# Finishing stage of a perceiver kernel: another order of the steps of neighbouring token groups, with other PSUM banks

### Which function is being tuned?

```python
# _L0_xattn_ref, end of the cross attention (a2_*), then its MLP
x_out = x + o @ li1_w + li1_b
h = gelu(_ln(x_out, ln3_g, ln3_b) @ li2_w + li2_b)
x = x_out + h @ li3_w + li3_b
...
# _L0_attn_ref, on _layernorm(x); 16 heads of 8
Q, K, V = lin(x, Wq, bq), lin(x, Wk1, bk1), lin(x, Wv, bv)
Wacc = cumsum(einsum('blhd,blhe->blhde', K, V), axis=1)
O1 = einsum('blhd,blhde->blhe', Q, Wacc)
E = V_raw[:, 1:] - O1[:, :-1]
k2 = sigmoid(z * 0.02); q2 = -leaky_relu(-Q[:, :-1] / sqrt(Dh), 0.02)
WE = cumsum(einsum('blhd,blhe->blhde', k2, E), axis=1)
O2 = einsum('blhd,blhde->blhe', q2, WE)
x = x + lin(O1 + O2, Wp, bp)
...
# _L0_ffn_ref, on _layernorm(x)
shared_out = silu(h @ sw1.T) @ sw2.T
gate = one_hot(argmax(probs)) * max(probs)          # 8 experts, hidden 256
x = x + shared_out + einsum('ebtd,bte->btd', expert_outputs, gate)
```

### What was edited?

The body of the program now interleaves three groups' work in another way. While the running sums of group x are formed, the front half of group x+1 (`proj`, `keep`, both norms, `hid`, `mlp`, `qkvz`) is put between them, and the experts of group x-1 too; the front half of group 0 stands ahead of the loop. Each `down` e comes behind the `up` products of about three later experts where it came behind those of one or two, and the routing's later steps, now a step `gate` of their own, come behind the second sum. The sums get banks 4 and 5 (HALVES) and the front half banks 2 and 3 (RING), where both had shared 4 and 5; the experts use banks 0 and 1 (`up` 0 to 9 all the one bank UP, but for the last group) and, once a group's sums are read, 4 and 5 too. The last two norms of a group get their own tiles and semaphores (`late_norms`, m0, mT), hT shares its tile with nT, hT_parts is doubled, and the residual is added in place in x0.

```diff
...
-        hT = sb("hT", [P, GN])
-        hT_parts = sb("hT_parts", [P, 2, GN], F16)
+        mT = sb("mT", [P, GN])
+        hT = nT
+        hT_parts = sb("hT_parts", [P, 2, 2, GN], F16)
...
+        m0 = w["inverse"].spread.rearrange("p (i c) -> p i c", i=GT)
...
-        norms = Norms(nc, sb, var_ready, rstd_ready, 3, "f")
-        TURNS = 4
+        norms = Norms(nc, sb, var_ready, rstd_ready, 2, "f")
+        late_norms = Norms(nc, sb, late_var_ready, late_rstd_ready, 1, "g")
...
-        RING, SUMS, TURN = 4, 6, 7
+        UP, DOWN, RING, HALVES, SUMS, TURN = 0, 1, 2, 4, 6, 7
...
-        up = lambda *ns: [("up", n) for n in ns]
-        down = lambda e: [("down", e)]
-        several = lambda kind, *ns: [(kind, n) for n in range(*ns)]
-        halves = lambda *ns: [("sum", n, h) for n in range(*ns) for h in range(2)]
...
-        OPENING = several("proj", GT) + [("keep",)] + T1 + T2
-        late = lambda e: [("late", e)]
-        BODY = [("moments", 0)] + late(6) + [("apply", 0)] + late(7) + [("turn", 0), ("logits",)] + several("hid", FT) + late(8) + [("mlp",)]
-        BODY += [("moments", 1)] + several("proj", GT) + [("apply", 1), ("keep",), ("turn", 1), ("next",)]
-        BODY += several("qkvz", GT) + up(0, 1) + [("prev",)] + up(2, 3)
-        BODY += halves(0, 1) + up(4, 5) + halves(1, 2) + up(6, 7) + halves(2, 3) + down(0) + halves(3, 4) + up(8, 9) + halves(4, 5) + down(1)
-        BODY += halves(5, 6) + up(10, 11) + halves(6, 7) + down(2) + halves(7, 8) + [("y",)] + up(12, 13) + [("turn", 2)]
-        BODY += down(3) + [("lin",), ("moments", 2)] + up(14, 15) + down(4) + [("apply", 2)] + up(16, 17)
-        BODY += [("turn", 3), ("low",)] + down(5)
-        TAIL = late(6) + late(7) + [("logits",)] + late(8) + up(0, 1, 2, 3)
+        up = lambda *ns: [("up", -1, n) for n in ns]
+        down = lambda e: [("down", -1, e)]
+        this = lambda kind, *arg: [(kind, 0) + arg]
+        then = lambda kind, *arg: [(kind, 1) + arg]
+        halves = lambda n: [("sum", 0, n, h) for h in range(2)]
...
+        several = lambda kind, *ns: [(kind, 1, n) for n in ns]
+        FRONT = several("proj", *range(GT)) + then("keep") + T1 + T2 + then("moments", 0) + then("power", 0) + then("added") + then("apply", 0)
+        FRONT += then("turn", 0) + several("hid", *range(FT)) + then("mlp") + then("moments", 1) + then("power", 1) + then("apply", 1)
+        FRONT += then("turn", 1) + then("next") + several("qkvz", *range(GT))
+        gate = [("gate", -1)]
+        FIRST = this("prev") + halves(0) + several("proj", 0, 1) + halves(1) + several("proj", 2, 3) + halves(2) + then("keep") + then("moments", 0)
+        FIRST += then("added") + halves(3) + then("power", 0) + then("apply", 0) + halves(4) + then("turn", 0) + several("hid", 0, 1)
+        FIRST += halves(5) + several("hid", 2, 3) + halves(6) + then("mlp") + halves(7) + this("y") + then("moments", 1) + this("turn", 2)
+        FIRST += then("power", 1) + this("lin") + then("apply", 1) + then("turn", 1) + this("moments", 2) + this("power", 2)
+        FIRST += several("qkvz", *range(GT)) + this("apply", 2) + then("next") + this("turn", 3) + this("low")
+        BODY = this("prev") + [("logits", -1)] + halves(0) + then("proj", 0) + up(0) + halves(1) + then("proj", 1) + gate + up(1)
+        BODY += halves(2) + then("added") + then("proj", 2) + up(2) + halves(3) + then("proj", 3) + up(3)
+        BODY += halves(4) + then("keep") + then("moments", 0) + up(4) + down(0) + up(5) + halves(5) + then("power", 0) + up(6) + down(1) + then("apply", 0) + up(7)
+        BODY += halves(6) + up(8) + down(2) + up(9) + halves(7) + then("turn", 0) + down(3) + several("hid", 0, 1) + this("y") + down(4)
+        BODY += several("hid", 2, 3) + this("turn", 2) + up(10) + then("mlp") + up(11) + this("lin") + then("moments", 1) + then("power", 1)
+        BODY += up(12) + down(5) + then("apply", 1) + up(13) + this("moments", 2) + this("power", 2) + then("turn", 1) + down(6) + up(14)
+        BODY += several("qkvz", 0, 1) + up(15) + this("apply", 2) + several("qkvz", 2, 3) + then("next") + this("turn", 3) + down(7) + this("low")
+        BODY += up(16, 17) + down(8)
+        TAIL = [("logits", -1)] + up(0, 1) + gate + up(2, 3)
...
         def program():
...
-            for step in OPENING:
-                yield step[0], 0, None, step[1:]
+            for kind, at, *arg in FRONT:
+                yield kind, 0, arg
             for x in range(GROUPS):
-                for kind, *arg in BODY:
-                    if kind == "late":
-                        if x >= 2:
-                            yield "down", None, x - 2, arg
-                    elif kind in AHEAD:
-                        if x < GROUPS - 1:
-                            yield kind, x + 1, None, arg
-                    elif kind not in EXPERTS or x:
-                        yield kind, x, x - 1, arg
-            for kind, *arg in TAIL:
-                if kind == "late":
-                    yield "down", None, GROUPS - 2, arg
-                else:
-                    yield kind, None, GROUPS - 1, arg
+                for kind, at, *arg in BODY if x else FIRST:
+                    if 0 <= x + at < GROUPS:
+                        yield kind, x + at, arg
+            for kind, at, *arg in TAIL:
+                yield kind, GROUPS - 1, arg
+
+        def up_bank(y, n):
+            return UP if n % 2 or (n < 10 and y < GROUPS - 1) else HALVES + 1
+
+        def down_bank(y, e):
+            return HALVES if e % 2 == 0 and (e > 2 or y == GROUPS - 1) else DOWN
+
+        def turn_bank(done):
+            return (UP, DOWN, HALVES, HALVES + 1)[done % 4]
...
+                        elif kind == "apply" and n < 2:
+                            if n == 1:
+                                dve.wait_ge(turned, x * 2 + 1)
+                            elif x:
+                                dve.wait_ge(shifted_up, x)
...
+                        elif kind == "apply":
+                            dve.wait_ge(late_turned, x * 2 + 1)
+                            late_norms.apply(dve, x, 0, m0, xo).then_inc(late_ready, 1)
...
                         elif kind == "turn":
-                            pe.wait_ge(norm_ready, x * TURNS + (n + 1))
+                            if n < 2:
+                                pe.wait_ge(norm_ready, x * 2 + (n + 1))
+                                if x:
+                                    pe.wait_ge(q2_ready, x)
+                                    pe.wait_ge(mT_ready, (x - 1) * 2 + n)
+                            else:
+                                pe.wait_ge(late_ready, x * 2 + (n - 1))
+                                if x < GROUPS - 1:
+                                    pe.wait_ge(nT_ready, x * 2 + n + 1)
...
+                            elif x >= 2:
+                                pe.wait_ge(acc_done, (x - 1) * NX + 2)
+                                pe.wait_ge(up_ready, (x - 1) * 2 * NX)
+                            else:
+                                pe.wait_ge(w_placed, 8)
                             tri = w["upto"] if n < GT else w["before"]
-                            nc.tensor.matmul(ps[:, RING + half, :], tri[:, :], pairs[:, n % 2, 512 * half:512 * half + 512],
+                            nc.tensor.matmul(ps[:, HALVES + half, :], tri[:, :], pairs[:, n % 2, 512 * half:512 * half + 512],
...
+                                pe.wait_ge(logits_shifted, y + 1)
...
+                            elif up_bank(y, n) == up_bank(y, n - 1):
+                                pe.wait_ge(up_ready, y * 2 * NX + n)
+                            elif n >= 2:
+                                pe.wait_ge(up_ready, y * 2 * NX + (n - 1))
+                            if up_bank(y, n) != UP:
+                                pe.wait_ge(sums_read, min(y + 2, GROUPS) * 4 * GT)
...
+                                last = nc.tensor.matmul(ps[:, up_bank(y, n), :], w["t1T"][:, n, :], hT_parts[:, y % 2, part, :], start=(part == 0), stop=(part == 1))
...
-                                pe.wait_ge(w_placed, 8)
+                            alone = n == 0 or down_bank(y, n) == down_bank(y, n - 1)
+                            pe.wait_ge(acc_done, y * NX + (n + 2 if alone else n + 1))
+                            if down_bank(y, n) != DOWN:
+                                pe.wait_ge(sums_read, min(y + 2, GROUPS) * 4 * GT)
...
```

More of the change, by code:

```diff
@@ L1550, in finish_tokens @@
         x0 = sb("x0", [P, GT, C])
-        added = sb("added", [P, GT, C])
         xo2 = sb("xo2", [P, 2, GT, C])
@@ new lines, in finish_tokens @@
+        T1 = [("t1", 0, q, q) for q in range(3)]
+        T2 = [("t2", 0, q, q + 3) for q in range(5)]
+        several = lambda kind, *ns: [(kind, 1, n) for n in ns]
+        FRONT = several("proj", *range(GT)) + then("keep") + T1 + T2 + then("moments", 0) + then("power", 0) + then("added") + then("apply", 0)
```

(96 more changed lines are left out.)

36 lines of the change are left out of this document (18 added, 18 removed).

### Where does the old version spend its time?

How to read it: one execution, slowest core, us unless ns; L and a number is a source line. 1 busy time by engine, 2 the same in 40 slices (tenths; PEclk the granted TensorE clock), 3 DMA queues, 4 the chain that set the end, 5 groups by cost and what they waited for, 6 DMA issues and landing times. The chain is left out here.

```text
span 1613.1 us, 26195 instructions
## 1 busy us (share of the span) xinstructions
PE 1432.4 (89%) x10361; PEld 694.8 (43%) x10361; DVE 1062.5 (66%) x2094; ACT 726.4 (45%) x872; POOL 562.7 (35%) x449
## 2 busy tenths in 40 slices
PE   4687776598999999999999999999999885989798
PEld 3455445233333333333333333333333452566557
DVE  8667878677866666566566576576565047577574
ACT  1445543244455555555555555545554321333334
POOL 5213216233564434434434335335342023314130
PEclk9989888699999999999999999999999897999999
DMA  7000000031021121022022021121120000000000
GB/s 127 1 1 1 0 0 22 29 79 44 25 54 36 33 54 46 23 55 51 18 55 50 25 55 44 29 51 44 29 50 8 21 8 7 1 1 14 7 1 14
DMA packets 75780, 48.84 MB, mean 30 GB/s; under 512 B 39432, under 2 KB 66704, under 8 KB 75664
## 3 DMA queue, kind: packets, MB, share of 16 engines
q1 hardware_dynamic: 73776, 47.23, 12.2%
q10 hardware_dynamic: 1888, 0.01, 0.1%
HBM read 30.04 MB, written 1.18 MB: 19 GB/s over the span
## 5 line engine op out<-in xcount | busy, mean ns | idle before, releaser
L1426 ACT ACTIVATE cross_expd<-banks 128x1024 f32<-128x1024 f32 x384 | 386.7, 1023 | 411.5 <-PE banks L1494 409.8
L1511 PE MATMUL banks<-cross_expd,keys 128*64 128x512 f32 (+1 forms) x1664 | 399.5, 603 | 6.8 <-ACT cross_expd L1426 1.0
L1494 PE MATMUL banks<-ahead_q,ahead_ctx_T 64*128 64x512 f16 x3072 | 388.2, 378 | 4.0 <-DMA ahead_q<-ahead_max_rows 2.0
L1106 DVE TENSOR_REDUCE ahead_part_max<-banks 128x1 f32<-128x512 f32 x256 | 175.7, 686 | 195.2 <-PE banks L1053 194.0
L1494 PEld LDWEIGHTS banks<-ahead_q,ahead_ctx_T 64*128 64x128 f16 x3072 | 152.7, 94 | 154.0 <-DMA ahead_q<-ahead_max_rows 27.5
L1511 PEld LDWEIGHTS banks<-cross_expd,keys 128*64 128x64 f32 (+1 forms) x1664 | 106.8, 136 | 184.7 <-issue 151.1
L1107 DVE TENSOR_REDUCE ahead_part_max<-banks 128x1 f32<-128x512 f32 x256 | 174.1, 680 | 0.0
L957 POOL TENSOR_TENSOR keys<-keys,context_mean 128x832 f32<-128x832 f32 x32 | 50.6, 1581 | 343.7 <-DVE context_mean L990 343.6
L1053 PE MATMUL banks<-ahead_ctx_T,ahead_q 64*128 64x512 f16 (+1 forms) x1024 | 151.6, 331 | 15.8 <-DVE ahead_part_max L1107 11.2
L966 POOL TENSOR_TENSOR context_rstd<-context_var,minus_half 128x13 f32<-128x13 f32 x32 | 77.7, 2427 | 171.9 <-DVE context_var L996 171.8
L1053 PEld LDWEIGHTS banks<-ahead_ctx_T,ahead_q 64*128 64x128 f16 x1024 | 42.6, 94 | 209.7 <-DVE ahead_part_max L1107 102.3
(11 more groups left out here) (255 smaller groups left out, 2011.4 us busy)
## 6 DMA issues: line engine op xcount, KB each, us to landing
ahead_q<-keys SPq DMA_DIRECT2D x120, 128.0 KB, 2.4
keys<-in_ctx SPq DMA_DIRECT2D x32, 384.0 KB
keys<-inverse_rows SPq DMA_DIRECT2D x64, 128.0 KB, 3.0
prep_x<-in_x SPq DMA_DIRECT2D x4, 256.0 KB, 4.3
li_a<-in_L_xattn_a_li_w SPq DMA_DIRECT2D x4, 256.0 KB, 4.2
ahead_q<-ahead_max_rows SPq DMA_DIRECT2D x64, 2.0 KB
attended<-in_L_ffn_expert_w SPq DMA_DIRECT2D x1, 1024.0 KB, 6.9
inverse_den<-attended SPq DMA_DIRECT2D x64, 2.0 KB, 2.0
```

The lines of the kernel that those rows point to most:

```text
L1106: reduce(part_max[:, k, 0:1], bank, AX.X, ALU.max).then_inc(done, 1)
L1426: act.activation(expd[:, e:e + 2, 512 * (j % 2):512 * (j % 2) + 512], two, ACT.Exp, scale=SCORE_SCALE / QUERY_SCALE).then_inc(exp_done, 1)
L1494: last = nc.tensor.matmul(ps[:, SCORE + 2 * k + r, :], ctx_T[rows, slot_of(i), at:at + P], q[rows, slot_of(i), 512 * half:512 * half + 512 ...
L1511: last = nc.tensor.matmul(ps[CY * half:CY * half + CY, SUM, :], ctx_n[0:m, slot_of(i), j, :], expd[0:m, k, 512 * half:512 * half + 512], s ...
```

### How long did it take before?

| what | value |
|---|---|
| time, median of 3 runs | 1613.53 us (1612.11 to 1614.77) |
| the profiled execution: its own time, its span | 1614.86 us, 1613.1 us |
| PE busy over the span | 1432.4 us (89%) |
| DVE busy | 1062.5 us (66%) |
| ACT busy | 726.4 us (45%) |
| POOL busy | 562.7 us (35%) |
| mean granted TensorE clock | 0.956 |

### What happened to the run time?

Change in run time: -0.4%.

The kernel with the change took 1607.26 us (median; 1603.34 to 1613.56) against 1612.94 us before, measured beside each other. The ratio is 0.996, 95% interval 0.9947 to 0.9973: some 6 us faster, where 16 had been forecast. The profiled execution has a span of 1605.2 us against 1613.1.

A forecast was written before the change was run, and what follows sets the result against it. TensorE and VectorE were taken as full where experts run between sums, the chain running over VectorE's contractions. From 1283.9 us, 44 + 61 + 70 + 70 + 68 = 313 gave 1597 us, range 1582 to 1612.

The forecast's parts named there:

- the last stretch: Last group's first contraction to the end: same work, fewer ups ahead of its sums; 66.8 us before, 68 forecast.
- The opening, up to the first group's first contraction: From the finishing stage's first projection: second group's projection leaves, but it had covered the second norm; 45.2 us to 44.
- First group to second: Between their first contractions: front half fills idle TensorE, but its steps still follow each other through four engines; 72.7 us to 61.
- The next two groups: Next two intervals: stay long, TensorE's work per group unchanged and middle VectorE-bound; 144.6 us together to 70 each, saving 4.6.
- The way to the other side: Middle groups: one order for all engines lets front-half stalls hold up sums; 80 us each gives about 1617; slower 0.11.

### Why was the prediction wrong?

The measured outcome is 1607.26 us against 1612.94 (0.996). Its main cause on the side of the gain is that TensorE's idle time among the first group's running sums was filled: the interval from the first group's first contraction to the second's fell from 68.0 to 59.1 us, and with that one part undone it took 70.8 us and the whole kernel was no faster than before (1618.8 us, ratio 1.001). On the other side the last stretch grew from 71.4 to 80.1 us, as the routing's steps and the order around them, laid out for a body with a front half, came to hold up the last group's sums. By interval the finishing stage gained 14.7 us up to the last group's sums (0.4, 8.9 and 5.3), of which the last stretch gives 8.7 back; that leaves 6.0 of the stage's 329.2 us. The prediction, 1597 us in a range of 1582 to 1612, had the direction and the mechanism of the gain; what failed is the term for the last stretch.

- **The opening, up to the first group's first contraction**, forecast 44 us, took 44.7 (45.2 before). Right, though this difference is smaller than the spread of the opening, which took 42.2 to 45.9 us in profiles of the same code.
- **First group to second**, forecast 61 us by filling TensorE's idle time among the sums with the next group's front half. It took 59.1. The mechanism is shown: with that front half put behind the sums again, the same interval took 70.8 us. The saving had been put at 11.7 us and was 8.9, since the interval before was 68.0 us and not 72.7: a row of the chain of waits had been taken for the group's first contraction and was one of its second sum. And not all of the 8.9 is filled idle time, as four `up` products (2.1 us of TensorE) left the interval for later ones.
- **The next two groups**, forecast 70 us each. They took 70.8 and 68.4 (144.6 before, 139.3 after). Right in sum. The first of the two took 68.6 to 70.9 us in profiles of the same code.
- **The last stretch**, from the last group's first contraction to the end, forecast 68 us on the ground that it "has the same work". It took 80.1. This is the step that failed, by 12.1 us in a total that missed by about 10. Of the 12.1, 4.6 are the same misreading: the stretch before was 71.4 us, not 66.8, and only 1.2 had been added for the `up` products that no longer stand ahead of the sums. The other 7.5 were not seen. The work wasn't the same: the four `up` products had come in (TensorE was busy with such products for 20.1 us in place of 16.7), and so had the routing's later steps of the third group, which held VectorE for 3.3 us.
- **The way to the other side** was sought in the two full middle groups, which were to swell to 80 us each. They shrank. The loss came where no front half is left to mix in.

The main cause of the lost part is the last group's body. It is the full body with the front half's steps left out, and what was laid out around them stays as it was. Taken over the last two intervals, from the third group's first contraction to the end, the change took 148.5 us, and two edits in that body took 5.5 us off:

- Giving the last body the order of before (ups in pairs among the sums, the last downs behind the final norm and one behind the logits) and two banks each for ups and downs brought 148.5 to 146.2. Neither part did it alone: two banks in the changed order left 148.4, and the old order with one bank for the ups took 151.9, as TensorE waited 8.5 us for Silus to free the bank. That last figure is of one profile; the medians of the whole kernel with one bank and with two were only 1.5 us apart.
- Moving the routing's later steps, in that body only, from behind the second sum to directly behind the logits brought 146.2 to 143.0, and the kernel to 1600.1 us (ratio to before 0.9913). Before, these steps ran during the front half, where VectorE had time. With the change they stand between two of the last group's sums; they held VectorE for 3.3 us, and TensorE waited 3.69 us. Behind that wait the granted clock was 0.72 over 6.2 us, which cost some 1.7 us more by an estimate from the matmuls' durations. The busy time shows it as well: VectorE had 46.7 us of work in the last stretch before, 50.3 with the change and 46.7 with both edits, which put the steps ahead of the group's first contraction.

The rival explanation, that these steps stand in the wrong place everywhere, is refuted: put beside the logits in every body they made the kernel 1614.21 us (ratio 0.9993, where the change has 0.996). They ran ahead of each group's first contraction and held up all that follows.

The kernel before took 143.3 us over the same two intervals, but that isn't like for like: with the change they hold the last group's projection too (7.9 us of TensorE), which had been made an interval earlier. So it stays open how much of the 8.7 us by which the last stretch grew is loss and how much is work that moved. Open too is how the 2.3 us of order and banks divide: with that edit TensorE's wait behind the routing steps shrank from 3.69 to 1.88 us and the clock stayed at 1.00, so that a good part may be the clock's, and no run moved the single steps one by one.

### What carries over to other kernels?

When a pipeline's body is packed for the case in which all its parts are there, look at the last pass by itself: steps that were free because something else limited the engine come to lie between steps where that engine sets the pace. A body of its own for the last pass gave 5.5 us over its last two intervals here, nearly as much as the whole change gave (6.0). And before an interval is read from a chain of waits, find its marks in the engine's own timeline: the chain names only the work that ended last, and a mark that was one sum late moved two terms of this forecast by some 4.6 us in opposite ways.

### What did the runs show of the hardware?

A small operation of VectorE can last as long as the GpSimd product that it meets. The 128x32 product that ranks the logits took 0.19 us in three of its four executions with the change and 1.94 us in the one within the last group's sums, where a 128x1024 product of GpSimd (1.95 us) had begun 0.06 us earlier; with the steps beside the logits in every body it took 1.97 us in the second group's, again beside such a product. Four normalising operations of 128x128 took 3.75 us beside GpSimd's products and 1.12 us without, both in the kernel with the change:

```profile
1442.43 3.85 POOL L1705 TENSOR_TENSOR keys<-keys 128x1024 f32<-128x1024 f32 x2 [1.35 <-DVE keys L1765]
...
1443.12 3.75 DVE L467 TENSOR_SCALAR keys<-fin_xo,fin_mv_g,fin_rstd_g 128x128 f32<-128x128 f32 x4
...
1566.74 1.12 DVE L467 TENSOR_SCALAR keys<-fin_xo,fin_mv_g,fin_rstd_g 128x128 f32<-128x128 f32 x4
```

Contractions that read PSUM (0.69 us) and the reduction behind them (1.22 us) kept their time beside the same products. The Trainium skill states in SBUF — State Buffer, Terms, that VectorE and GpSimd arbitrate for a shared port pair which one instruction holds to its end while "the loser **fully blocks**"; the rank product agrees, as it ends with GpSimd's. The Trainium skill adds in GPSIMD Engine Reference, Key points, that the contention is with VectorE's instructions that have two SBUF inputs or run in a two-port mode; the rank product has two SBUF inputs, and the contractions, with one of two inputs in PSUM, agree from the other side.

The granted clock of TensorE was 0.72 from 1534.80 to 1541.00 us, behind its wait of 3.69 us, with four matmuls of a sum at 2.84 us in place of 1.96; behind a wait of 1.88 us at the like place, in the kernel with the old order and two banks in the last body, it stayed at 1.00.
